# Three re-orderings in a decoder layer: r's last chunks, the feed-forward's pieces and centring, the cross output's halves

**Profiler page.** One profiled execution on the slowest core, in us unless ns is written; L12 is line 12 of the kernel. 1 busy time (PEld: TensorE's weight loads), 2 busy tenths in 40 slices (PEclk: granted clock), 3 DMA queues, 4 the chain that ended last, 5 costly groups with the idle time before them and its releaser, 6 DMA issues.

```text
span 1059.7 us, 17148 instructions
## 1 busy us (share of the span) xinstructions
PE 916.5 (86%) x6794; PEld 742.6 (70%) x6794; DVE 811.1 (77%) x1206; ACT 502.6 (47%) x695; POOL 157.1 (15%) x210
## 2 busy tenths in 40 slices
PE   3658899998999989999889899999999557988895
PEld 2547888888888888889778688888778433444442
DVE  5868969789697797968658478778897676777763
ACT  4444352543515436252432345443453225878784
POOL 3001021110211102110100200000000113343431
PEclk9688989899998999989989999999999877999998
DMA  9211011020010200105031131333202312212120
GB/s 263 99 56 47 10 34 60 11 81 20 31 60 11 83 19 30 41 11 188 3 120 39 57 118 48 121 119 119 91 37 71 111 41 80 90 60 90 60 71 30
DMA packets 36945, 72.36 MB, mean 68 GB/s; under 512 B 6467, under 2 KB 7235, under 8 KB 35851
## 3 DMA queue, kind: packets, MB, share of 16 engines
q1 hardware_dynamic: 35754, 68.29, 19.1%
q0 software_dynamic: 1120, 3.10, 1.1%
HBM read 57.76 MB, written 12.58 MB: 66 GB/s over the span
## 4 chain that ended last, share of the span: by engine, by line
PE 43%; DVE 30%; issue 18%; ACT 3%; POOL 3%; DMA 2%; DVEq 0%; POOLq 0%; ACTq 0%
PE P L62 6%; PE P L63 5%; PE P L64 5%; PE S L669 5%; DVE rec L1675 4%; PE S L775 4%; DVE R L960 3%; PE S L62 3%; DVE xf L917 3%; PE S L64 3%; PE S L63 3%; DVE K L963 2%; DVE E L1669 2%; PE P L629 1%; PE P L746 1%
## 5 line engine op out<-in xcount | busy, mean ns | idle before, releaser
L669 PE MATMUL S<-R,K 128*128 128x128 f32 x896 | 114.6, 281 | 13.3 <-DVE K L963 12.3
L669 PEld LDWEIGHTS S<-R,K 128*128 128x128 f32 x896 | 108.1, 193 | 20.2 <-issue 10.6
L2029 PE MATMUL P<-wq,xqT 128*128 128x512 bf16 x256 | 69.1, 394 | 7.3 <-ACT xqT L1977 6.2
L369 POOL TENSOR_TENSOR sm<-sm,mhalf 128x16 f32<-128x16 f32 x8 | 30.6, 3828 | 282.3 <-DVE sm L1010 282.3
L960 DVE TENSOR_TENSOR R<-R,D 128x512 f32<-128x512 f32 x96 | 65.8, 686 | 4.1 <-PE S L669 4.1
L1669 DVE TENSOR_SCALAR E<-S,upper 128x2048 f32<-128x2048 f32 x16 | 37.6, 2349 | 39.2 <-PE S L1518 39.0
L2037 PE MATMUL S<-wq,hqT 128*128 128x512 bf16 x256 | 60.6, 392 | 3.9 <-ACT hqT L1982 3.9
L917 DVE TENSOR_TENSOR xf<-P,xx 128x1024 f32<-128x1024 f32 x40 | 48.8, 1221 | 19.3 <-PE P L629 18.7
L2085 DVE TENSOR_REDUCE s<-gc 128x1 f32<-128x2048 f32 x16 | 36.6, 2285 | 30.8 <-ACT gc L1989 30.8
L629 PE MATMUL P<-stack,w2s 98*128 98x256 f32 x160 | 29.9, 314 | 28.0 <-DVE xf L917 23.2
L1675 DVE RECIPROCAL rec<-S 128x512 f32<-128x512 f32 x16 | 53.6, 3350 | 0.7 <-PE S L1533 0.5
(11 more groups left out here) (279 smaller groups left out, 2787.2 us busy)
## 6 DMA issues: line engine op xcount, KB each, us to landing
wch<-in_wff SPq DMA_DIRECT2D x32, 256.0 KB, 3.1
cwch<-in_wff SPq DMA_DIRECT2D x8, 1024.0 KB, 6.8
xt<-in_x SPq DMA_DIRECT2D x8, 512.0 KB, 4.8
y<-in_x SPq DMA_DIRECT2D x8, 512.0 KB, 3.6
out<-y SPq DMA_DIRECT2D x8, 512.0 KB, 3.2
cxt<-out SPq DMA_DIRECT2D x8, 512.0 KB, 3.8
ct<-in_ctx SPq DMA_DIRECT2D x8, 512.0 KB, 5.3
cxr<-out SPq DMA_DIRECT2D x8, 512.0 KB, 6.7
```

What stands on the lines that cost most here:

```text
L669: mm = pe.matmul(ps[:, b, k, :, :].rearrange("p a t -> p (a t)"), K[:, r % 2, T * g:T * g + T], right_tokens(g, i), start=True, stop=True)
L2029: pe.matmul(Hp[:, cols], xqT[t % 2][:, k, :], w1q[:, k, cols], start=k == 0, stop=False)
```

**Old kernel.**

| what | before |
|---|---|
| time, median of 3 runs (lowest to highest) | 1060.78 us (1060.74 to 1063.16) |
| the profiled execution: its time, its span | 1061.54 us, 1059.7 us |
| busy over the span: TensorE, VectorE, ScalarE, GpSimd | 916.5, 811.1, 502.6, 157.1 us |
| steps of the first block with value products | 130 to 579 us, eight, about 64 us apart |
| granted clock in 453 to 455, 457 to 463 and 465 to 476 us (one such step) | 1.00, 0.50, 1.00 |
| granted clock in 387 to 408 us (the same place one step earlier) | 1.00 |
| granted clock, mean in 131 to 194, 194 to 258, 258 to 322, 322 to 386 us | 0.95, 0.95, 0.95, 0.92 |
| cross attention, the outputs' first matmuls | 630 to 859 us |
| feed-forward, period of one tile in 900 to 1020 us | 10.6 us |
| TensorE, VectorE, ScalarE, GpSimd busy in 900 to 1030 us | 114.45, 97.33, 106.42, 55.36 us |

**Reference program.**

```python
# 1: RWKV-6 time mixing (w, k, v, r, g mixed from x and its shifted copy)
a = tanh(xxx @ maa_w1).reshape(B, T, 5, 32); m = einsum('btfd,fdc->fbtc', a, maa_w2)
xw = x + xx * (time_maa_w + m[0])          # likewise xk, xv, xr, xg
r, k, v = xr @ W_r.T, xk @ W_k.T, xv @ W_v.T
g = silu(xg @ W_g.T); w = time_decay + tanh(xw @ wd1) @ wd2
y = wkv6(r, k, v, w, u)                    # the recurrence, here 16 blocks of 128 tokens, 8 heads of 64
x = x + (norm_per_head(y) * ln_gamma + ln_beta) * g @ W_o.T
# 2: cross attention, 16 heads of 32, over ctx
probs = softmax(clip(where(attend, q @ k.T / scale, -1e4), -50, 50))
x = x + layer_norm(rs * ((probs @ v) @ Wo.T + bo)) * ln_gamma + ln_beta
# 3: feed-forward, both layers with ternary weights and 8-bit activations
def bitlinear(x, w, b):
    xn = layer_norm(x)
    s = 127 / clip(max(abs(xn)), 1e-5)     # per token
    return clip(round(xn * s), -128, 127) / s @ ternary(w).T + b
x = x + bitlinear(gelu(bitlinear(x, w1, b1)), w2, b2)
```

**Change tried.** The numbers stored and the products made stay what they were; the order changes in three places.

- First block, TensorE: the chunks 0 and 1 of r's projection (12 matmuls each) stood together behind the value products. Now chunk 0 stands between the first and the second mix and chunk 1 between the value products of the pair's two blocks.
- Cross attention, TensorE: the output product did, for each of four k, low, high times low, high. Now it waits for the high half alone, does all that uses the high half, and then waits for the low half.
- Feed-forward: GpSimd takes the second power behind the pieces. ScalarE centres the GELU output ahead of the copy of the turned row, and squares it behind that copy. VectorE computes the inverse scale of tile f ahead of tile m's maximum and variance, and the remaining scaling of tile f behind them.

```diff
@@ -647,6 +647,12 @@
                              (W[n][0][:, k, :], W[n][1][:, k, :]), k == 0, k == NC - 1)
             return mm
 
+        def values(b):
+            for h in range(H):
+                mm = pe.matmul(X2[:, C * b + N * h:C * b + N * h + N], A[:, b, h // 2, h % 2, :],
+                               V[:, b, N * h:N * h + N], start=True, stop=True)
+            return mm
+
         def level(r, i):
 
             if i == 0:
@@ -764,17 +770,22 @@
                 if s_:
                     pe.wait_ge(k_ready, q + 1)
                 mix(p, 0, X0)
+            if s_:
+                if f:
+                    pe.wait_ge(a_tanh, 2 * (p + 1))
+                channel_major("r", X1, 0)
+            if f:
                 pe.wait_ge(mix_ready, 5 * p + 1)
                 mix(p, 1, X0)
             if t_:
                 pe.wait_ge(A_part, 5 * (r + 1))
                 pe.wait_ge(A_wide, 3 * (r + 1))
                 pe.wait_ge(v_ready, r + 1)
-                for b in range(2):
-                    for h in range(H):
-                        mm = pe.matmul(X2[:, C * b + N * h:C * b + N * h + N], A[:, b, h // 2, h % 2, :],
-                                       V[:, b, N * h:N * h + N], start=True, stop=True)
-                mm.then_inc(y_done, 1)
+                values(0)
+            if s_:
+                channel_major("r", X1, 1).then_inc(r_done, 1)
+            if t_:
+                values(1).then_inc(y_done, 1)
             if last:
                 x["k_chunk"](0, 1)
                 x["k_chunk"](0, 2)
@@ -782,14 +793,6 @@
                 x["sum_weights"]()
                 x["project_bv"]()
                 x["v_rows"](0, 0)
-            if s_:
-                if f:
-                    pe.wait_ge(a_tanh, 2 * (p + 1))
-                elif t_:
-                    pe.wait_ge(bonus_ready, r + 1)
-                for m in range(2):
-                    mm = channel_major("r", X1, m)
-                mm.then_inc(r_done, 1)
             if f:
                 pe.wait_ge(xf_ready, 5 * p + 1)
                 for k in range(NC):
@@ -1503,6 +1506,17 @@
             return product(pe, ps, (xh[:, k, T * b:T * b + T], xl[:, k, T * b:T * b + T]),
                            (W[n][0][:, k, :], W[n][1][:, k, :]), first, k == NC - 1)
 
+        def out_high(ps, b):
+            for k in range(NC):
+                high = os_[0][:, k, T * b:T * b + T]
+                pe.matmul(ps, high, W["o"][1][:, k, :], start=False, stop=False)
+                pe.matmul(ps, high, W["o"][0][:, k, :], start=False, stop=False)
+
+        def out_low(ps, b):
+            for k in range(NC):
+                mm = pe.matmul(ps, os_[1][:, k, T * b:T * b + T], W["o"][0][:, k, :], start=False, stop=k == NC - 1)
+            return mm
+
         def scores(q, b):
 
             if b == 0:
@@ -1584,11 +1598,13 @@
                 if isinstance(r, int) and r == 0:
                     pe.wait_ge(wsplit_lo, 4)
                     pe.wait_ge(bias_lo, 2)
-                pe.wait_ge(ol_ready, r + 1)
+                pe.wait_ge(oh_ready, r + 1)
                 for b in range(2):
                     add_row(S[:, b, :])
-                    for k in range(NC):
-                        mm = token_major("o", os_, S[:, b, :], b, k, False)
+                    out_high(S[:, b, :], b)
+                    if b == 0:
+                        pe.wait_ge(ol_ready, r + 1)
+                    mm = out_low(S[:, b, :], b)
                 mm.then_inc(out_done, 1)
             if f:
                 q_chunk(p, 0)
@@ -1914,9 +1930,6 @@
             if f is not None:
                 pool.wait_ge(s_var, f + 1)
                 pool.tensor_tensor(s1[f % 2][:, 0:1], s1[f % 2][:, 1:2], fmhalf[:, 0:1], ALU.pow).then_inc(s_pow1, 1)
-            if m is not None:
-                pool.wait_ge(s_var2, m + 1)
-                pool.tensor_tensor(s2[m % 2][:, 3:4], s2[m % 2][:, 2:3], fmhalf[:, 0:1], ALU.pow).then_inc(s_pow2, 1)
             if f is not None:
                 if f == 0:
                     pool.wait_ge(s_zero, 3)
@@ -1936,6 +1949,8 @@
                         pool.wait_ge(s_piece, 3 * f + i + 1)
                         pool.tensor_tensor(pr[:, i + 1:i + 2], pr[:, i:i + 1], pc[:, 3 * i:3 * i + 1], ALU.subtract).then_inc(s_pres, 1)
             if m is not None:
+                pool.wait_ge(s_var2, m + 1)
+                pool.tensor_tensor(s2[m % 2][:, 3:4], s2[m % 2][:, 2:3], fmhalf[:, 0:1], ALU.pow).then_inc(s_pow2, 1)
                 if m == 0:
                     pool.wait_ge(biases_in, 16)
                 pool.wait_ge(xr_in[m % 2], 16 * (m // 2 + 1))
@@ -1975,11 +1990,6 @@
                 act.wait_ge(s_p_turned, t + 1)
                 act.activation(xqT[t % 2][:, 0:NC, :], TX[:, 0:NC, :].bitcast(I16), ACT.Copy, bias=-OFFSET).then_inc(s_xT_ready, 1)
                 act.activation(xqT[t % 2][:, NC, :], TX[:, NC, :], ACT.Copy).then_inc(s_pT_ready, 1)
-            if b is not None:
-                act.wait_ge(s_h_turned, b + 1)
-                if b >= 2:
-                    act.wait_ge(s_o_done, b - 1)
-                act.activation(hqT[b % 2][:, :, :], TH[:, :, :].bitcast(I16), ACT.Copy, bias=-OFFSET).then_inc(s_hT_ready, 1)
             if m is not None:
                 act.wait_ge(s_gelu, m + 1)
                 act.activation(s2[m % 2][:, 1:2], s2[m % 2][:, 0:1], ACT.Copy, scale=-1.0 / FF).then_inc(s_mean, 1)
@@ -1987,6 +1997,12 @@
                 if m >= 1:
                     act.wait_ge(s_gm, m)
                 act.activation(gc[:, :], g[:, :], ACT.Identity, bias=s2[m % 2][:, 1:2]).then_inc(s_centered, 1)
+            if b is not None:
+                act.wait_ge(s_h_turned, b + 1)
+                if b >= 2:
+                    act.wait_ge(s_o_done, b - 1)
+                act.activation(hqT[b % 2][:, :, :], TH[:, :, :].bitcast(I16), ACT.Copy, bias=-OFFSET).then_inc(s_hT_ready, 1)
+            if m is not None:
                 act.wait_ge(s_centered, m + 1)
                 act.activation(sq[:, :], gc[:, :], ACT.Square, accum_out=s2[m % 2][:, 4:5]).then_inc(s_square, 1)
 
@@ -2058,7 +2074,7 @@
             dve.wait_ge(s_xc, f + 1)
             dve.tensor_reduce(s[:, 2:3], x[:, :], AX_X, ALU.max, apply_absolute_value=True).then_inc(s_xmax, 1)
 
-        def front_scale(f):
+        def front_inverse(f):
 
             x, s = xt[f % 2], s1[f % 2]
             dve.wait_ge(s_xmax, f + 1)
@@ -2066,6 +2082,10 @@
             dve.tensor_scalar(s[:, 2:3], s[:, 2:3], s[:, 0:1], 1e-5, ALU.mult, ALU.max).then_inc(s_xclip, 1)
             dve.wait_ge(s_xclip, f + 1)
             dve.reciprocal(s[:, 3:4], s[:, 2:3]).then_inc(s_xrec, 1)
+
+        def front_scale(f):
+
+            x, s = xt[f % 2], s1[f % 2]
             if f >= 2:
                 dve.wait_ge(s_gelu, f - 1)
             if f == 0:
@@ -2083,6 +2103,10 @@
             s = s2[m % 2]
             dve.wait_ge(s_centered, m + 1)
             dve.tensor_reduce(s[:, 5:6], gc[:, :], AX_X, ALU.max, apply_absolute_value=True).then_inc(s_hmax, 1)
+
+        def middle_variance(m):
+
+            s = s2[m % 2]
             dve.wait_ge(s_square, m + 1)
             dve.tensor_scalar(s[:, 2:3], s[:, 4:5], 1.0 / FF, EPS_LN, ALU.mult, ALU.add).then_inc(s_var2, 1)
 
@@ -2115,9 +2139,13 @@
                 output(o)
             if f is not None:
                 front(f)
+                front_inverse(f)
+            if m is not None:
+                middle(m)
+                middle_variance(m)
+            if f is not None:
                 front_scale(f)
             if m is not None:
-                middle(m)
                 middle_scale(m)
 
         def open_early():
```

**Outcome.** Change in run time: -1.5%.

| what | before | after |
|---|---|---|
| time, median of 4 runs each (lowest to highest) | 1060.76 us (1057.64 to 1063.16) | 1044.57 us (1043.98 to 1044.79) |
| span of the profiled execution | 1059.7 us | 1042.2 us |

The kernel became faster: the ratio is 0.985, with a 95% interval from 0.982 to 0.987.

The account below looks back on a forecast made before the run. The parts have different limits, the feed-forward's a loop through ScalarE of 10.6 us a tile. Summed: 1060.8 us, minus 7 (feed-forward), minus 5 (cross output), plus 1 (first block), so 1050 us; range 1042 to 1059.

Parts of the forecast that it names:

- the feed-forward's: Feed-forward: period falls from 10.6 us to 10.1 us a tile, saving 7 us over some 15 tiles.
- The loop behind the first wait: Feed-forward: without the wait for the pieces, a loop through gm closes over two tiles, together about 20.1 us.
- The leg from square to gm: Feed-forward loop: from the square's end to gm's end 3.0 us, some 0.2 more behind tile f's scaling.
- what follows: Feed-forward loop after gm: its turn, both products (8.0 us), turns, copies, centring, hqT and square; 16.9 us assumed.
- the copy's wait of 1.74 us: Feed-forward, ScalarE: the copy's wait for the turned pieces goes once GpSimd takes the pieces first.
- The cross output: Cross attention's output product: 5 us saved, from TensorE's waits for the low half and at the end.
- the first term: Cross output: most of TensorE's 4.1 us of waits for the low half, in six times, goes.
- The term for the end: Cross output: about 1.2 us, one VectorE pass, saved at the end.
- The first block: First block: filling the wait between mixes against a later y; plus 1 us over all steps.
- a new wait of 3 us: First block: TensorE has only 6 us of work for y's 9 us series and waits about 3 us.
- the stretch at half clock behind the old wait: First block: chunk 0 fills TensorE's 1.2 us wait and may avoid the half clock following in most steps.
- 16.5 us at full clock: First block: from first mix to y's turn, against 17.6 before with half clock and about 15 without.

**Why the prediction was right in direction and range and short in size.**

Forecast were 1050 us with a range of 1042 to 1059; measured were 1044.57 us, 16.2 us less than before instead of 10.8. The term that was mis-sized is the feed-forward's, forecast at 7 us saved and measured at 15.5.

**The main cause.** The kernel became 1.5% faster because the feed-forward's period fell from 10.58 to 9.49 us a tile (15.5 us from the first to the last output in the trace). With the feed-forward's orders alone the kernel took 1046.0 us against 1062.9. GpSimd's and ScalarE's orders do it together: with both and VectorE's old order the outputs span 140.3 us, as with all three (140.6); with GpSimd's alone 153.9, with ScalarE's alone 147.8, before 156.3. Each alone leaves a wait. GpSimd's order (the pieces of the inverse scale ahead of the second power) frees ScalarE's copy of the first product's rows, but the copy of the second product's rows behind it (hqT) then waits 1.63 us until TensorE has turned (transposed) gm, the quantized GELU output. With ScalarE's order (centring ahead of hqT, the square behind it) alone, the first copy still waits 1.57 us for the pieces.

**The loop behind the first wait (the mis-sized step).** The prediction saw that a longer loop would close, over two tiles (from ScalarE's square over gm, its turn and both products on TensorE to ScalarE's next copies, centring, hqT and square), and put it at 20.1 us, so 7 us saved. It is the right loop, and it measured 19.0 us. The leg from square to gm held (3.2 us, as forecast). Too long was what follows: 16.9 us assumed, 15.8 us measured (0.95 for gm's turn, 8.3 for both products and the next turns, 6.55 for copies, centring, hqT and square). About 0.35 us of that miss can be placed on ScalarE: from the copy's start to the square's end it took 6.90 us in the old order and takes 6.55 in the new one, where the operation behind centring does not read its result and hqT no longer waits 0.10 us for gm's turn. Where the other 0.7 us lie is open, as only the products (8.0 us) have a figure of their own in the forecast. The same shorter leg, with VectorE's maximum over gc that no longer holds up the variance, took 0.5 us off the period in the kernel with ScalarE's order alone (1053.4 against 1062.9 us), which had been expected not to change at all. An error of 0.55 us in 10 became an error of 7 us in the gain, since the gain is the small difference of two periods, times 14 steps. The remaining 1.6 us of the 15.5 are in the last step, which was 8.13 and is 6.49 us.

The prediction also had the copy's wait of 1.74 us go. Its cause went, the late pieces, but 0.72 and 1.29 us by turns are left, for the pieces' turn behind the second product in TensorE's queue.

The Trainium skill, page "Perfetto Trace Analysis", section "Optimizing Scalar/DVE Operations", says that a ScalarE operation's profiled latency exceeds the time for which it holds the engine, because the acknowledgement of its writes overlaps with the next instruction. The trace agrees for neighbours that don't depend on each other: hqT lasted 1.85 us and the square behind it started after 1.76 us, while a square behind its own input started 2.04 us after an operation of 2.00 us.

**The cross output.** Forecast: 5 us saved, 4 from TensorE's waits for the output's low half in six steps and about 1.2 at the end. The stretch from ScalarE's first to its last copy of the high half (coh) became 4.4 us shorter (32.3 to 31.5 us a step), so the first term held. It was not run alone, but this stretch took 223.4 to 223.5 us in the traces of all seven kernels with the old order, before among them, and 219.1 us only with the new one. The term for the end missed: from the last coh copy to the output's reader 12.1 us became 10.4, but four kernels that kept the old order there showed 10.8 to 11.0 as well, so about 0.4 us of this can be put down to the change.

**The first block.** Forecast: plus 1 us, with a new wait of 3 us that eats what filling the old one brings. With this part alone (chunk 0 of r's projection moved between the first two mixes, chunk 1 between the value products) the kernel took 1068.1 us against 1062.9 (0.2% to 0.6% slower), so plus 5 us and not plus 1. The size of the wait held, 3.4 us. Its place did not: the prediction had TensorE wait at the turn of y, behind 9 us of VectorE, ScalarE and GpSimd. It waits earlier, at the projection of v (the v rows), for the third mix, which VectorE takes behind the sum and the statistics of y. The prediction also said that the change may avoid the stretch at half clock behind the old wait, and forecast 16.5 us at full clock from VectorE's first mix to the turn of y. The clock falls during the new wait instead (1.00, 0.58 and 0.50 granted in three stretches of 3 us around it), and the 16.5 us are 17.4 in the step ahead of this one, where 3.4 us are at half clock, and 18.5 in this one, with 6.8 us. That chunk 1 between the value products is what costs was shown by leaving it behind them: 1053.2 us, 14.9 us less than with both chunks moved, and faster than before. Two things go with it: TensorE's waits for the third mix fall from 17.2 to 9.8 us in five steps, and the time at half clock falls from 30.7 to 13.7 us in seven.

What chunk 0 wins it wins by the clock, as far as the runs show. With chunk 0 moved alone TensorE waits for the mixes no less than before (9.8 us in five steps against 8.4), and seven steps took 436.1 us, where the old order in a trace with as little half clock took 435.7. With it alone all ten runs were granted 0.951 or 0.952 of the clock over the kernel; of 32 runs of the kernel before only three had 0.950, and these took 1053.2 to 1055.2 us. The whole change with chunk 1 left behind the value products was not run.

**The sum.** The timed parts fit: the ratio of the feed-forward alone, 0.982, times that of the first block alone, 1.004, is 0.986, and the full change has 0.985. What remains for the cross output is then about 1 us and not the 4.4 us of the trace; the intervals are wide enough for both.

**What to carry to other kernels.**

When one wait in a pipeline of several engines is to go, write down every loop that leads back to it, with the neighbours in their new order, before pricing the change; two orders that each bring little can bring much together, because each removes the wait to which the other's gain is passed on. Take the legs of a loop from start to start, in the order that the new program has, and not as a sum of durations. And when independent work is moved ahead of a result, ask first what else the result's readers hold back in their queue: here the third mix stood behind y on VectorE, and 1.4 us of work a step in the wrong place on TensorE cost the kernel 15 us: 7 us more of waits in the five steps looked at, and 17 us more at half clock in seven.

**What the runs showed of the hardware that was not expected.**

- TensorE's clock in the first block differs between executions of the same program. Steps of the kernel before took 62.3 us where 1.00 was granted throughout 387 to 408 us, and 64.7 to 66.9 us in the others that take mixes, whose mean clock was 0.95 or lower. With the first block as before, the first copy of the cross attention's output half came at 618.3 to 630.0 us in five traces, 627.4 in that of before, against 632.0 and 633.6 with both chunks moved. ScalarE's eighth copy of dg (the start of the last step with value products) stood at 537.56 us in the execution of 1034.66 us that was profiled of the kernel with GpSimd's and ScalarE's orders, and at 547.78 us in the trace of before; the five executions of that kernel went from 1034.66 to 1048.95 us. The Trainium skill, page "TensorE: Matmul & The Clock Gate", Part 1, says that the same kernel can show different numbers of slow matmuls from run to run; these runs agree.
- The difference is not small beside the effects studied: the kernel before itself ranged from 1053.16 to 1067.58 us in 19 runs, and a single execution does not tell a change of 5 us in this block.
